# Adjacency products of the attention units in high and low parts, on eight cores

## What was changed

All eight units take their adjacency products from high and low parts. ScalarE rounds the rows of a unit to `x_h` (stage XS) once they are normalised, GpSimd subtracts to get `x_l` (stage XS on its own list, one instruction for each of two tiles), and `aq` is split once into `aq_h` (ScalarE) and `aq_l` (VectorE). TensorE makes three `F32R` products in place of one float32 product: the two with `x_h` for both blocks first, then, after a wait for `x_l`, the third. The new tiles lie over buffers that are dead by then. The orders of TensorE, ScalarE, VectorE and GpSimd are new lists; SyncE's stays.

```diff
+X_PARTS = {(0, 0, 0), (0, 0, 1), (0, 1, 0), (0, 1, 1), (1, 0, 0), (1, 0, 1), (1, 1, 0), (1, 1, 1)}
...
+        aq_h, aq_l = sb("aq_h", [P, NT, AQ], F32R), sb("aq_l", [P, NT, AQ], F32R)
...
+        x_h = [sb("x_h", [P, 2 * NT, D], F32R, over="wo_l"), sb("x_h_late", [P, 2 * NT, D], F32R, over="wl_h")]
+        x_l = [sb("x_l", [P, 2 * NT, D], F32R, over="wv0_h"), sb("x_l_late", [P, 2 * NT, D], F32R, over="wl_l")]
...
+            def y_in_parts(pair, layer, h, which, m):
+
+                blocks = [(yb[i % 2], slice(i * P, (i + 1) * P)) for i in ((0, 1) if which == "YA" else (2, 3))]
+                pe.wait_ge(aq_lo.sem, aq_lo.after(0, ("SM", 1)))
+                pe.wait_ge(x_hi.sem, x_hi.after(pair, ("XS", layer, h)))
+                for b, c in blocks:
+                    take(b, pair, (which, layer, h))
+                    for t in range(NT):
+                        pe.matmul(b.t[:, 0:YW], x_h[pair][:, NT * h + t, c], aq_h[:, t, m], start=t == 0, stop=False)
+                        pe.matmul(b.t[:, 0:YW], x_h[pair][:, NT * h + t, c], aq_l[:, t, m], start=False, stop=False)
+                pe.wait_ge(x_lo.sem, x_lo.after(pair, ("XS", layer, h), 2))
+                for b, c in blocks:
+                    for t in range(NT):
+                        mm = pe.matmul(b.t[:, 0:YW], x_l[pair][:, NT * h + t, c], aq_h[:, t, m], start=False, stop=t == NT - 1)
+                    mm.then_inc(b.full, 1)
+
             def y(pair, layer, h, which):
 
+                m = slice(0, YW) if layer == 0 else slice(2, 2 + YW)
+                if (pair, layer, h) in X_PARTS:
+                    return y_in_parts(pair, layer, h, which, m)
                 wait_normed(pair, layer, h)
-                m = slice(0, YW) if layer == 0 else slice(2, 2 + YW)
...
+            def x_high(pair, layer, h):
+
+                s, stage = ((0, ("KVN", h)), (1, ("NRM", 0, h)))[layer]
+                for done in (normed, normed_1):
+                    act.wait_ge(done[s].sem, done[s].after(pair, stage))
+                t = slice(NT * h, NT * h + NT)
+                nc.scalar.activation(x_h[pair][:, t, :], x_of(pair, layer)[:, t, :], ACT.Copy).then_inc(x_hi.sem, 1)
...
+            def x_rest(pair, layer, h):
+                pool.wait_ge(x_hi.sem, x_hi.after(pair, ("XS", layer, h)))
+                for t in range(NT * h, NT * h + NT):
+                    nc.gpsimd.tensor_tensor(x_l[pair][:, t, :], x_of(pair, layer)[:, t, :], f32(x_h[pair][:, t, :]), ALU.subtract).then_inc(x_lo.sem, 1)
```

GpSimd's list, as the one of which most is new:

```diff
     "POOL": """
-    XT.0.0 XT.0.1 XT.0.2 XT.0.3 WS.0.0 WS.0.1 WS.0.2 WS.0.3 XT.1.0 XT.1.1 XT.1.2 XT.1.3 V.1.0 V.1.1 V.1.2 V.1.3
-    DS.0.0.0 DS.0.0.1 DS.1.0.0 DS.1.0.1 DS.0.1.0 DS.0.1.1 DS.1.1.0 LB.0.0 DS.1.1.1 LB.0.1 LB.1.0 LB.1.1
+    XT.0.0 XT.0.1 XT.0.2 WS.0.0 XT.0.3 WS.0.1 WS.0.2 WS.0.3 XT.1.0 XT.1.1 XT.1.2 XT.1.3 XS.0.0.0 XS.0.0.1 V.1.0 V.1.1
+    V.1.2 DS.0.0.0 V.1.3 XS.1.0.0 XS.1.0.1 DS.0.0.1 XS.0.1.0 DS.1.0.0 DS.1.0.1 XS.0.1.1 DS.0.1.0 XS.1.1.0 XS.1.1.1
+    DS.0.1.1 DS.1.1.0 LB.0.0 DS.1.1.1 LB.0.1 LB.1.0 LB.1.1
```

More of the change, by code:

```diff
@@ L24 @@
     "PE": """
[L25 to L32, removed]
+    ZL.0.0 ZL.0.1 ZL.0.2 ZL.0.3 WO.0.0 WO.0.1 WO.0.2 WO.0.3 GL.0.0 ZG.0.0 ZG.0.1 V.0.0 V.0.1 V.0.2 V.0.3 ZG.0.2 ZG.0.3
+    LT.0.0 GL.0.1 GG.0.0 RB.0.0 LT.0.1 RB.0.1 GG.0.1 ZL.1.0 HB.0.0 ZL.1.1 ZL.1.2 GL.1.0 HB.0.1 KT.0.0 ZL.1.3 KV.0.0
+    ZG.1.0 KT.0.1 GL.1.1 ZG.1.1 LT.1.1 KV.0.1 GG.1.0 ZG.1.2 ZG.1.3 YA.0.0.0 HB.1.0 YB.0.0.0 LT.1.0 V.1.0 QK.0.0.0
+    GG.1.1 RB.1.0 QT.0.0.0 V.1.1 HB.1.1 V.1.2 YA.0.0.1 RB.1.1 KT.1.0 YB.0.0.1 V.1.3 KV.1.0 KT.1.1 QK.0.0.1 U.0.0.0.0
+    QT.0.0.1 KV.1.1 DEN.0.0.0 U.0.0.0.1 YA.1.0.0 YB.1.0.0 YA.1.0.1 YB.1.0.1 QK.1.0.0 U.0.0.1.0 QK.1.0.1 QT.1.0.0
+    DEN.0.0.1 QT.1.0.1 U.0.0.1.1 YA.0.1.0 U.1.0.0.0 YB.0.1.0 DEN.1.0.0 U.1.0.0.1 QK.0.1.0 U.1.0.1.0 YA.0.1.1 YB.0.1.1
+    DEN.1.0.1 QT.0.1.0 U.1.0.1.1 QK.0.1.1 U.0.1.0.0 DEN.0.1.0 QT.0.1.1 U.0.1.0.1 YA.1.1.0 YB.1.1.0 YA.1.1.1 QK.1.1.0
+    U.0.1.1.0 YB.1.1.1 DEN.0.1.1 QT.1.1.0 U.0.1.1.1 QK.1.1.1 U.1.1.0.0 QT.1.1.1 DEN.1.1.0 U.1.1.0.1 L3.0.0 U.1.1.1.0
     DEN.1.1.1 U.1.1.1.1 L3.0.1 L3.1.0 L3.1.1
@@ L35 @@
     "ACT": """
[L36 to L45, removed]
@@ L46 @@
-    STA.1.1.1 NRM.1.1.1 L3.0.1 L3.1.0 L3N.0.1 L3N.1.0 L3.1.1 L3N.1.1
+    XT.0.0 WL.0.0 XT.0.1 WL.0.1 WL.0.2 WL.0.3 XT.0.2 XT.0.3 WS.0.0 WS.0.1 WS.0.2 ZL.0.0 WS.0.3 WG.0.0 WG.0.1 ZL.0.1
+    ZL.0.2 ZL.0.3 WG.0.2 WG.0.3 SM.0.0 WO.0.0 WO.0.1 WO.0.2 WO.0.3 ZG.0.0 ZG.0.1 V.0.0 GE.0.0 V.0.1 V.0.2 GL.0.0 V.0.3
+    XT.1.0 XT.1.1 ZG.0.2 GE.0.1 ZG.0.3 GL.0.1 XT.1.2 XT.1.3 GG.0.0 ZL.1.0 HE.0.0 ZL.1.1 ZL.1.2 GG.0.1 KT.0.0 HE.0.1
+    GE.1.0 ZL.1.3 ZG.1.0 KT.0.1 KV.0.0 GE.1.1 KVN.0.0 GL.1.0 ZG.1.1 KV.0.1 KVN.0.1 XS.0.0.0 ZG.1.2 GG.1.0 YA.0.0.0
@@ new lines @@
+    GL.1.1 ZG.1.3 HE.1.0 YB.0.0.0 XS.0.0.1 V.1.0 QK.0.0.0 GG.1.1 V.1.1 TB.0.0.0 V.1.2 YA.0.0.1 KT.1.0 HE.1.1 XB.0.0.0
+    YB.0.0.1 V.1.3 KT.1.1 QK.0.0.1 KV.1.0 KVN.1.0 XS.1.0.0 DEN.0.0.0 TB.0.0.1 KV.1.1 KVN.1.1 XS.1.0.1 YA.1.0.0
+    YB.1.0.0 YA.1.0.1 YB.1.0.1 STA.0.0.0 NRM.0.0.0 XB.0.0.1 QK.1.0.0 TB.1.0.0 QK.1.0.1 XS.0.1.0 DEN.0.0.1 TB.1.0.1
+    YA.0.1.0 XB.1.0.0 STA.0.0.1 YB.0.1.0 NRM.0.0.1 XB.0.1.1 DEN.1.0.0 XS.0.1.1 XB.1.0.1 XB.0.1.0 YA.0.1.1 YB.0.1.1
+    QK.0.1.0 TB.0.1.0 DEN.1.0.1 STA.1.0.0 NRM.1.0.0 XS.1.1.0 QK.0.1.1 DEN.0.1.0 STA.1.0.1 TB.0.1.1 NRM.1.0.1 XS.1.1.1
@@ L47 @@
+    YA.1.1.0 YB.1.1.0 YA.1.1.1 QK.1.1.0 YB.1.1.1 TB.1.1.0 DEN.0.1.1 STA.0.1.0 QK.1.1.1 NRM.0.1.0 XB.1.1.1 TB.1.1.1
+    DEN.1.1.0 STA.0.1.1 XB.1.1.0 L3.0.0 STA.1.1.0 DEN.1.1.1 NRM.1.1.0 NRM.0.1.1 STA.1.1.1 NRM.1.1.1 L3.0.1 L3N.0.0
+    L3N.0.1 L3.1.0 L3N.1.0 L3.1.1 L3N.1.1
     """,
     "DVE": """
-    WL.0.0 WL.0.1 WL.0.2 WS.0.0 WL.0.3 WS.0.1 ZL.0.0 WS.0.2 ZL.0.1 WS.0.3 WG.0.0 WG.0.1 ZL.0.2 WG.0.2 WG.0.3 ZL.0.3
-    WO.0.0 SM.0.0 WO.0.1 WO.0.2 WO.0.3 ZG.0.0 ZG.0.1 GL.0.0 SM.0.1 V.0.0 LT.0.0 V.0.1 V.0.2 V.0.3 ZG.0.2 GL.0.1 GG.0.0
@@ L51 @@
[L51 to L55, removed]
@@ L56 @@
-    QM.0.1.1 AV.0.1.0.1 QK.0.1.1 NRM.1.0.0 RES.1.0.1 STA.1.0.1 AV.0.1.1.0 NRM.1.0.1 AV.0.1.1.1 QM.1.1.0 RES.0.1.0
-    STA.0.1.0 QK.1.1.0 AV.1.1.0.0 QM.1.1.1 AV.1.1.0.1 RES.0.1.1 QK.1.1.1 STA.0.1.1 NRM.0.1.0 AV.1.1.1.0 RES.1.1.0
+    WL.0.0 WL.0.1 WL.0.2 WL.0.3 WS.0.0 WS.0.1 WS.0.2 ZL.0.0 WG.0.0 WS.0.3 ZL.0.1 WG.0.1 WG.0.2 ZL.0.2 ZL.0.3 WO.0.0
+    WO.0.1 WG.0.3 WO.0.2 WO.0.3 ZG.0.0 SM.0.0 ZG.0.1 V.0.0 GL.0.0 V.0.1 SM.0.1 V.0.2 V.0.3 LT.0.0 ZG.0.2 GL.0.1 ZG.0.3
+    LT.0.1 RB.0.0 GG.0.0 RB.0.1 HB.0.0 GG.0.1 ZL.1.0 ZL.1.1 EG.0.0 ZL.1.2 HB.0.1 KT.0.0 EG.0.1 ZL.1.3 KV.0.0 GL.1.0
@@ new lines @@
+    KT.0.1 GL.1.1 ZG.1.0 ZG.1.1 KV.0.1 GG.1.0 KVN.0.0 LT.1.1 HB.1.0 ZG.1.2 LT.1.0 QM.0.0.0 KVN.0.1 ZG.1.3 QK.0.0.0
+    GG.1.1 RB.1.0 EG.1.0 HB.1.1 RB.1.1 AV.0.0.0.0 KT.1.0 EG.1.1 QM.0.0.1 AV.0.0.0.1 QK.0.0.1 KT.1.1 KV.1.0 KVN.1.0
+    KV.1.1 KVN.1.1 RES.0.0.0 STA.0.0.0 AV.0.0.1.0 QM.1.0.0 AV.0.0.1.1 QK.1.0.0 NRM.0.0.0 QM.1.0.1 QK.1.0.1 AV.1.0.0.0
+    AV.1.0.0.1 RES.0.0.1 STA.0.0.1 NRM.0.0.1 AV.1.0.1.0 QM.0.1.0 AV.1.0.1.1 RES.1.0.0 QK.0.1.0 STA.1.0.0 AV.0.1.0.0
+    QM.0.1.1 AV.0.1.0.1 QK.0.1.1 RES.1.0.1 NRM.1.0.0 STA.1.0.1 NRM.1.0.1 AV.0.1.1.0 RES.0.1.0 AV.0.1.1.1 QM.1.1.0
@@ L58 @@
+    QK.1.1.0 STA.0.1.0 QM.1.1.1 AV.1.1.0.0 AV.1.1.0.1 RES.0.1.1 QK.1.1.1 NRM.0.1.0 STA.0.1.1 AV.1.1.1.0 RES.1.1.0
     AV.1.1.1.1 L3.0.0 STA.1.1.0 NRM.1.1.0 L3N.0.0 NRM.0.1.1 RES.1.1.1 STA.1.1.1 L3.0.1 NRM.1.1.1 L3.1.0 L3N.0.1
@@ L269, in resnorm_kernel @@
         consts_act = Signal(sem("consts_act"), "ACT", ("SM",))
+        aq_hi, aq_lo = Signal(sem("aq_hi"), "ACT", ("SM",)), Signal(sem("aq_lo"), "DVE", (("SM", 1),))
+        x_hi, x_lo = Signal(sem("x_hi"), "ACT", ("XS",)), Signal(sem("x_lo"), "POOL", ("XS",), 2)
         xt_hi = Signal(sem("xt_hi"), "ACT", ("XT",))
@@ L685, in constants @@
                 act.wait_ge(small_in, 16 * SMALL_LOADS)
+                nc.scalar.activation(aq_h[:], aq[:], ACT.Copy).then_inc(aq_hi.sem, 1)
                 nc.scalar.activation(scalars[:, 2:3], scalars[:, 0:1], ACT.Exp, scale=-1.0)
@@ L840, in _ @@
                              "KVN": kvn, "YA": half_of(y, "YA"), "YB": half_of(y, "YB"), "QK": factor_cols,
-                             "TB": k_copy, "DEN": den, "XB": bias_residual, "STA": sta, "NRM": nrm,
+                             "TB": k_copy, "DEN": den, "XS": x_high, "XB": bias_residual, "STA": sta, "NRM": nrm,
                              "L3": l3, "L3N": l3n})
@@ L878, in constants @@
                 else:
+                    dve.wait_ge(aq_hi.sem, aq_hi.after(0, ("SM", 0)))
+                    nc.vector.tensor_tensor(aq_l[:], aq[:], f32(aq_h[:]), sub).then_inc(aq_lo.sem, 1)
                     dve.wait_ge(consts_act.sem, consts_act.after(0, ("SM", 0)))
@@ L1122, in _ @@
             schedule("POOL", {"ZL": project("ZL", z_h, z_l, z_whole), "ZG": project("ZG", z_h, z_l, z_whole),
-                              "V": project("V", v_h, v_l, v_whole), "WS": split_wo, "XT": xt_split, "DS": sums, "LB": out_bias})
```

(1 more changed line is left out.)

## What the kernel has to compute

```python
x = layernorm(x + L0(x, adj))        # two learned graphs, masked by adj, then K @ v @ W_O
x = layernorm(x + L1(x, wq, wk, adj, bm))
x = layernorm(x + L2(x, wq, wk, adj, bm))
x = layernorm(x + einsum('bnf,nm->bmf', x, adj) + bias)

def L1(x, wq, wk, wm, bm):           # wm is adj
    q = einsum('c,bcn->bn', wq, x)
    k = einsum('c,bcn->bn', wk, x)
    scores = leaky_relu(q[:, None, :] + k[:, :, None], 0.01)
    att = softmax(scores, axis=-1)
    agg = einsum('bcn,bmn->bcm', x, att)
    return relu(einsum('oc,bcm->bom', wm, agg) + bm[None, :, None])
```

## Baseline

| what | before |
|---|---|
| median of 3 runs | 246.23 us (245.88 to 253.52) |
| profiled execution: its own time / span of its slowest core | 245.15 us / 243.4 us |
| busy of the span: TensorE, VectorE, ScalarE, GpSimd | 228.2, 162.9, 111.3, 67.2 us |
| granted TensorE clock, 8 cores | 0.987 to 0.992 |
| TensorE busy from 100 to 200 us | 25.0, 25.0, 25.0, 24.87 us of each 25 |
| VectorE busy from 175 to 200, from 200 to 225 us | 18.3 us, 23.9 us |
| ScalarE copy of one 128x512 tile to `F32R` (L668), median | 623 ns |

### Its profile

One profiled execution on the slowest core, in us unless ns is written; L12 is line 12 of the kernel. 1 busy time (PEld: TensorE's weight loads), 2 busy tenths in 40 slices (PEclk: granted clock), 3 DMA queues, 4 the chain that ended last, 5 costly groups with the idle time before them and its releaser, 6 DMA issues.

```text
span 243.4 us, 3183 instructions; the slowest of 8 cores (240.1 to 243.4 us)
## 1 busy us (share of the span) xinstructions
PE 228.2 (94%) x1074; PEld 165.6 (68%) x1074; DVE 162.9 (67%) x402; ACT 111.3 (46%) x251; POOL 67.2 (28%) x52
## 2 busy tenths in 40 slices
PE   7879999999899999999999999999999999998950
PEld 6567889889899999988887485466545844443310
DVE  0139592630895855795857694669389859998992
ACT  2357642221644240737663644634745456417342
POOL 0428300001510000002372024607060606644430
PEclk9999999999999999999999999999999999999995
DMA  4999260000200000000060000000000000002038
GB/s 62 269 294 303 65 229 0 3 1 0 90 0 0 3 0 3 0 0 1 3 215 0 0 0 0 4 0 1 0 0 0 0 3 1 0 0 88 0 61 198
DMA packets 6607, 11.54 MB, mean 47 GB/s; under 512 B 1216, under 2 KB 1856, under 8 KB 6592
## 3 DMA queue, kind: packets, MB, share of 16 engines
q1 hardware_dynamic: 6592, 11.35, 16.3%
HBM read 9.25 MB, written 2.10 MB: 47 GB/s over the span
## 4 chain that ended last, share of the span: by engine, by line
PE 79%; DVE 9%; DMA 4%; SPq 2%; issue 2%; ACT 1%; ACTq 0%
PE bank_p L422 24%; PE bank_y L603 12%; PE bank_u L629 11%; PE bank_p L629 6%; PE bank_g L629 6%; PE bank_g L422 5%; DMA x<-in_w_v 4%; PE bank_y L639 3%; PE bank_g L429 2%; PE bank_g L430 2%; PE bank_u L422 2%; PE bank_y L542 2%; PE bank_u L647 1%; DVE x_late L1059 1%; PE bank_g L563 1%
## 5 line engine op out<-in xcount | busy, mean ns | idle before, releaser
L629 PE MATMUL bank_u<-att,y_out 128*128 128x512 f32 x64 | 28.8, 592 | 0.0
L1020 DVE TENSOR_SCALAR att<-k_exp,ab 128x512 f32<-128x512 f32 x32 | 23.2, 771 | 7.9 <-ACT k_exp L802 7.6
L1089 POOL TENSOR_TENSOR den_sum<-att 128x512 f32<-128x512 f32 x8 | 11.6, 1454 | 45.5 <-DVE att L1020 45.5
L629 PEld LDWEIGHTS bank_u<-att,y_out 128*128 128x128 f32 x64 | 11.8, 190 | 13.0 <-issue 12.7
L895 DVE SCALAR_TENSOR_TENSOR z_l<-z_h,bank_p 128x512 fp32r<-128x512 f32 x14 | 9.6, 685 | 15.5 <-ACT z_h L714 15.4
L714 ACT ACTIVATE z_h<-bank_p 128x512 fp32r<-128x512 f32 x14 | 8.3, 599 | 25.4 <-PE bank_p L422 20.1
L1111 POOL TENSOR_TENSOR xt_l<-xt_in,xt_h 128x512 fp32r<-128x512 f32 x6 | 8.2, 1370 | 41.2 <-ACT xt_h L695 41.0
L1102 POOL TENSOR_TENSOR v_l<-v_whole,v_h 128x512 fp32r<-128x512 f32 x4 | 5.2, 1310 | 51.2 <-ACT v_whole L718 51.2
L422 PE MATMUL bank_p<-xt_h,wg_h 128*128 128x256 f32 x64 | 18.0, 281 | 0.0
L422 PE MATMUL bank_p<-xt_h,wg_l 128*128 128x256 f32 x64 | 17.8, 279 | 0.0
L422 PE MATMUL bank_p<-xt_l,wg_h 128*128 128x256 f32 x64 | 17.8, 279 | 0.0
(11 more groups left out here) (194 smaller groups left out, 591.8 us busy)
## 6 DMA issues: line engine op xcount, KB each, us to landing
xt_in<-in_xt SPq DMA_DIRECT2D x6, 256.0 KB, 5.2
att<-in_w_l SPq DMA_DIRECT2D x4, 256.0 KB, 7.9
x<-in_w_o SPq DMA_DIRECT2D x4, 256.0 KB, 8.4
x<-in_w_v SPq DMA_DIRECT2D x4, 256.0 KB, 10.5
wg_stage<-in_w_g SPq DMA_DIRECT2D x4, 256.0 KB, 7.2
x<-in_xn SPq DMA_DIRECT2D x2, 512.0 KB, 4.5
x_late<-in_xn SPq DMA_DIRECT2D x2, 512.0 KB, 4.3
out<-x SPq DMA_DIRECT2D x4, 256.0 KB, 3.2
```

Of the source, the lines that this page charges most:

```text
L629: mm = pe.matmul(b.t[:], y_out[pair][:, h, i, y_cols(layer, ot)], att[n][:, i, :], start=i == 0, stop=i == KD - 1)
L1020: nc.vector.tensor_scalar(att[n][:, i, :], k_exp[n][:], ab[:, pair, h, 0, i:i + 1], ab[:, pair, h, 1, i:i + 1], mult, vmax).then_inc(att_v ...
L1089: pool_own.link(pool, nc.gpsimd.tensor_tensor(den_sum[n][:], att[n][:, 0, :], att[n][:, 1, :], ALU.add))
```

## On the chip

The kernel now needs 0.92% more time.

The changed kernel took 247.84 us (median of 9 runs, 246.81 to 249.0) against 245.88 us (9 runs) for the kernel before: a ratio of 1.0092, 95% interval 1.0065 to 1.0119. It is slower by 0.9%, which is within 2% and yet clear of the noise. Its profiled execution took 246.81 us, its slowest core spanned 245.0 us. In some executions, and in most of those of the experiments, the cores of one die, or of both, ran at a lower granted clock and took some 3 to 8% longer; kernels are compared without such cores.

The account below looks back on a forecast made before the run. TensorE was taken to set the time: 246.2 us less 6.3 saved, plus 2.5 for stalls (2) and VectorE stretching (0.5), summed to 242.4 us. The forecast given was 242.2 us, 8 chances in 10 between 238.8 and 247.0 us.

Parts of the forecast that it names:

- That TensorE sets the time here: In the attention part, at the adjacency products, TensorE is busy without a gap and the chain of waits up to 222 us runs through it.
- The saving, 6.3 us: Sixty-four adjacency products on TensorE fall from 0.455 us each (29.1 us) to 0.36 us as three part products (22.8 us).
- The stalls, 2 us, from low parts that come late: TensorE waits for low parts, ready 3.8 us after the rows are normalised; 2 us of stalls counted in all.
- the one unit of which the prediction said that TensorE would stall for 1 to 3 us: Unit (0, 1, 1): normalising ended at 165.0 us, products began at 167.1 us, GpSimd was busy until 169.9 us.
- GpSimd's extra 21 us stretch VectorE, 0.5 us: More GpSimd work stretches some of VectorE's att writes (0.53 us undisturbed, up to 1.5 us), mostly off the path; 0.5 us counted.
- The new orders help: Outside the unit expected to stall, low parts had a longer lead and the new orders help; no size of its own.
- The way to the other side: Low parts late in all eight units, TensorE stalling 1.5 us each, VectorE 1 us: 253 us; slower by over 2%: 0.08.

## Review

### Why the prediction was wrong

The prediction was 242.2 us, a gain of 1.6%; measured were 247.84 us, a loss of 0.9% and outside its range of 238.8 to 247.0 us.

**Main cause.** TensorE waits at the exit of its stages for ScalarE's copies. The changed kernel issues the products of a stage for both PSUM banks side by side: all with the high parts for the two banks, then all with the low parts. So both banks become full within 0.24 us of each other, and the next stage, which needs the first of them, waits for ScalarE's copy. There are 11 such handoffs; each loses 0.40 to 0.49 us, but one of them up to 1.55 us where the copy also stood behind other work in ScalarE's list. That is 5.1 to 6.2 us on every core. Two runs isolate it. With each block finished before the next, all else as in the changed kernel, the span of a core was 1.2 us under the kernel before; the changed kernel was 1.85 us over it, and 2.55 us over it on the other chip with the old lists for the start. So the order of the products is worth 3.0 to 3.8 us; the rest of the 5.1 to 6.2 us stayed or came back as other waits. With the new orders and the old float32 products, no parts at all, the same side-by-side order made the span 3.6 us longer.

**That TensorE sets the time here**: right. Where float32 products in the side-by-side order lengthened its stretches of adjacency products by 3.4 us, the span grew by 3.6 us.

**The saving, 6.3 us**: right in kind, too large. A float32 record was priced at 0.228 us, by dividing the length of 16 records by 16; that length holds the tail of the last one. From start to start it is 0.217 us (a unit's 16 records take 3.48 us), so a product costs 0.435 us, three part products 0.357 us, and the saving of 64 products is 5.0 us. (64 times the 0.36 us of the prediction is 23.0, not 22.8 us, and its sum gives 242.4, not the 242.2 us it forecast; both slips are small beside the miss.) The Trainium skill, FP8 and Floating Point Precision, section TensorE Precision Notes, has true float32 as 4 passes through the array. The trace shows two records, 0.217 us apart, and does not show the passes; by that page a pass would take 0.109 us, an estimate, while a part product of the same width takes 0.119 us. Three part products in place of one float32 product save 18% here, not the 25% that three passes of four would.

**The stalls, 2 us, from low parts that come late**: the step that failed. The prediction compared when the rows are ready with when the products begin, looked for stalls at the entrance of a stage alone, and put its exit at nothing. In the changed kernel the low parts cost TensorE at most 0.2 us on any core; in the one unit of which the prediction said that TensorE would stall for 1 to 3 us they were there 1.6 us early. The stalls were at the exit of the stage, and about three times as large. Every sign of them was in the diff: the two loops over the blocks, with both `then_inc` in the second. In the trace before, the copies of 0.39 us lay 0.87 us apart, hidden under the other bank's 0.87 us of products. The Trainium skill, Perfetto Trace Analysis, section Matmuls, says that independent groups should rotate through the banks so that one is emptied while the next is filled; the runs agree, and show that it is not enough to use two banks: they must also become full at different times.

**GpSimd's extra 21 us stretch VectorE, 0.5 us**: not as described. The mean of VectorE's `att` writes fell from 771 to 723 ns. The side work as a whole (rounding, subtractions, splitting `aq`), kept while the products stayed float32, cost about 1.2 us over the new orders alone, 0.8 us of it in TensorE's stretches of adjacency products.

**The new orders help** against late low parts: not shown. By themselves, with float32 products and no parts, they took 0.4 us off; the parts under the old orders of all stages were not run.

**The way to the other side** that it named, a loss of 12 us by late low parts in every unit, did not happen; the loss came by a way that it had not named.

The sum at equal clock, against before: orders -0.4, side work +1.2, cheaper products -5.0; the measured +1.85 leaves +6.05 for the waits at the banks, where the trace has 5.1 to 6.2 us. With parts and each block finished before the next, 25.9 us went into the products where their pace allows 22.8 us. Of the 3.1 us between, three waits make 1.7 to 2.6 us (a copy queued behind ScalarE's rounding of the next rows, one late low part, the maximum of q); the rest is in gaps of at most 0.2 us each.

A dip of the granted clock to 0.81 from about 18 to 30 us in the changed kernel's trace is not what makes it slower. On a chip where the kernel before had about the same mean clock (0.979 against 0.981) the changed one was still 1.85 us behind, and on one without the dip, with the old lists for the start, 2.55 us.

### What to carry to other kernels

When products are split into several passes, keep the loop over the output banks outermost, and finish one bank before the next is begun. With two banks, what counts is the time between the moments at which they become full: it has to cover the copy and its signals (about 0.75 us here, of which 0.39 us is the copy; banks filled 0.71 us apart lost only 0.02 us each). The copy must also be next in its engine's list: behind a rounding of 1.06 us it cost TensorE up to 1.55 us. A change that makes a bank's products cheaper shrinks that time as well, so price the exit of each stage anew, not only its entrance; and take the pace of matmuls from start to start.

### What was not expected of the hardware

Two ScalarE copies of 258 columns from two banks, issued one behind the other, took 0.66 us together where one alone takes 0.39 us, so they overlap by 0.12 us.

The same lists for the start met a granted clock of 0.85 and 0.86 (mean of 15 to 30 us, TensorE busy throughout) in two traces and 1.00 in a third, on another chip than the second, with TensorE just as busy ahead of it (13.5 us of the first 15 on both the second and the third). What decides it stays open.
